# Paired indirect transfers wait for one landing and a fill, and GpSimd makes the experts' normalized rows

### What does this kernel compute?

```python
def _ffn(x, gate_w, gate_b, w1, b1, w2, b2):      # 8 experts, the 2 best of each token
    probs = softmax(einsum('bsd,ed->bse', x, gate_w) + gate_b)
    topk_vals, topk_idx = top_k(probs, 2)
    h = relu(einsum('bsd,edh->bseh', x, w1) + b1)         # 256 hidden units
    expert_out = einsum('bseh,eho->bseo', h, w2) + b2
    sel = take_along_axis(expert_out, topk_idx[..., None], axis=2)
    return sum(sel * topk_vals[..., None], axis=2)

def _attn(x, Wq, Wkv_down, Wk_up, Wv_up, Wo):     # 8 heads of 32
    q = x @ Wq.T; kv = x @ Wkv_down.T; k = kv @ Wk_up.T; v = kv @ Wv_up.T
    return softmax(q k^T / sqrt(32)) v @ Wo.T

x = x + 0.5 * _ffn(layernorm(x))                  # stage A
x = x + _attn(layernorm(x))                       # stage B
x = x + 0.5 * _ffn(layernorm(x))                  # stage C
```

### What does the change do?

Between two pairs GpSimd now fills a tile of 800 columns, and waits for the landing of the first transfer of the pair in front (each transfer of a pair has a semaphore of its own) where it waited for both. Readers still wait for both. The normalized rows of stages A and C are made by GpSimd where ScalarE made them; those of stage B stay on ScalarE. All wanted times of the plan have new values, and `PARTS` has a length for the rows on GpSimd and 3.3 in place of 2.5 for a pair.

```diff
...
-PERIOD, FIRST_B = 63.13, 306.72
-WANTED = {"norm": -127.24, "scaled": 40.38, "xT": 39.47, ("q", 0): -250.29, ("k", 0): 5.18, ("v", 0): 54.98,
-          ("v", 1): -13.77, ("q", 1): -143.65, ("k", 1): -160.17, "wo": 17.86}
-GROUP_GAP, MAX_PACE, S_FIRST, S_PACE, PV, ADD, SUM = 10.95, 8.34, -55.65, 6.64, -21.51, 20.92, 60.72
-A_LEAD, A_PACE, A_ROUTE, A_NORMS = 38.99, 16.09, 61.66, 6.02
-C_NORM, C_ROUTE, C_FIRST, C_PACE, C_GATHER = 103.6, 24.95, 22.51, 33.14, 325.7
-LOAD_AHEAD, W_AHEAD = -162.41, -47.49
-B_SHIFT = [-25.02, 86.3, -212.16, 16.52, 16.06, -100.68, 2.27, 18.71, -75.38, 28.32, 28.45, -57.8, 15.98, 3.91, 135.57, 122.22]
-A_SHIFT = [-208.77, -69.78, -15.45, -55.73, -16.27, 76.96, 38.74]
-C_SHIFT = [5.66, 55.45, 11.03, 72.97, -46.53, -297.85, 109.48]
-GAP = 4.4
+PERIOD, FIRST_B = 63.24, 53.17
+WANTED = {"norm": -319.87, "scaled": 132.48, "xT": 16.79, ("q", 0): -300.12, ("k", 0): 5.86, ("v", 0): 65.62,
+          ("v", 1): -78.65, ("q", 1): -3.02, ("k", 1): -339.01, "wo": 62.75}
+GROUP_GAP, MAX_PACE, S_FIRST, S_PACE, PV, ADD, SUM = 16.8, 9.64, -72.75, 13.8, -9.46, 29.43, 57.63
+A_LEAD, A_PACE, A_ROUTE, A_NORMS = 29.51, 16.36, 32.14, 36.12
+C_NORM, C_ROUTE, C_FIRST, C_PACE, C_GATHER = 102.88, 47.51, 51.31, 37.8, 429.62
+LOAD_AHEAD, W_AHEAD = -261.92, -10.84
+B_SHIFT = [-54.04, 37.03, -194.71, 29.62, 36.33, -293.05, -54.16, 32.35, -12.98, 32.71, 17.74, -47.25, 62.48, -28.85, 120.97, 135.13]
+A_SHIFT = [-425.22, -140.55, -64.2, -65.62, -28.05, 170.04, 6.9]
+C_SHIFT = [63.31, 54.34, 8.79, 59.91, -5.42, -173.66, 92.55]
+GAP = 3.8
...
     "norm": ((("DVE", 1.8), ("ACT", 0.45)), 0.0), "scaled": ((("DVE", 1.0), ("ACT", 1.4)), 0.0),
+    "rows": ((("DVE", 1.0), ("POOL", 1.9)), 0.0),
     "xT": ((("PE", 0.45), ("ACT", 0.48), ("DVE", 0.61)), 0.0), "xTf": ((("PE", 0.45), ("ACT", 0.48)), 0.0),
...
     "rank1": ((("PE", 0.3), ("DVE", 0.25)), 0.0), "gate": ((("DVE", 0.9),), 0.0),
-    "rank2": ((("PE", 1.0), ("DVE", 4.6)), 0.0), "scat": ((("POOL", 2.5),), 3.0),
+    "rank2": ((("PE", 1.0), ("DVE", 4.6)), 0.0), "scat": ((("POOL", 3.3),), 3.0),
     "xload": ((("SP", 0.48),), 4.8), "wload": ((("SP", 1.1),), 5.0),
...
     "y": ((("PE", 1.75), ("DVE", 0.65)), 0.0), "ystore": ((("SP", 0.48),), 4.2),
-    "gat": ((("POOL", 2.5),), 3.0), "comb": ((("DVE", 2.6),), 0.0), "store": ((("SP", 0.48),), 2.5),
+    "gat": ((("POOL", 3.3),), 3.0), "comb": ((("DVE", 2.6),), 0.0), "store": ((("SP", 0.48),), 2.5),
     "weights": ((("SP", 6.5),), 3.0), "b2": ((("PE", 1.9), ("ACT", 0.48)), 0.0), "cen": ((("PE", 2.0), ("DVE", 0.75)), 0.0),
...
         self.key, self.wanted, self.name = key, wanted, name
-        self.parts, self.lag = PARTS[name]
+        self.parts, self.lag = PARTS["rows" if name == "scaled" and key[0] != "B" else name]
         self.banks = GROUP if name in ("max", "rmax", "s") else 1
...
         ident = sb("ident", [P, P])
+        pause = sb("pause", [P, 800])
         ones = sb("ones", [P, P])
...
         y_out = [sem(f"y_out{i}") for i in range(YS_RING)]
-        gy_in = [sem(f"gy_in{i}") for i in range(Y_RING)]
-        scat_in = {s: [sem(f"scat_in{s}{i}") for i in range(XN_RING)] for s in "AC"}
+        gy_in = [[sem(f"gy_in{i}_{k}") for k in range(2)] for i in range(Y_RING)]
+        scat_in = {s: [[sem(f"scat_in{s}{i}_{k}") for k in range(2)] for i in range(XN_RING)] for s in "AC"}
         zero_in = {s: sem("zero_in" + s) for s in "AC"}
...
         def scattered(s, b):
-            return 32 * TILES * len([old for old in range(b % XN_RING, b + 1, XN_RING) if CHUNK_OF[s][old] != DENSE[s]])
+            return 16 * TILES * len([old for old in range(b % XN_RING, b + 1, XN_RING) if CHUNK_OF[s][old] != DENSE[s]])
...
                     for b in range(FIRST[c], FIRST[c] + CHUNKS[c]):
-                        sp.wait_ge(scat_in[s][b % XN_RING], scattered(s, b))
+                        for k in range(2):
+                            sp.wait_ge(scat_in[s][b % XN_RING][k], scattered(s, b))
                 if i >= XS_RING:
...
-            before = {step: old for old, step in zip(order["POOL"], order["POOL"][1:])}
+            indirect = [step for step in order["POOL"] if step[2] in ("scat", "gat")]
+            before = {step: old for old, step in zip(indirect, indirect[1:])}
...
                 old = before.get(at.step)
+                linked(pool.memset(pause[:], 0.0))
                 if old and old[2] == "scat":
...
                     b = FIRST[c] + t // TILES
-                    pool.wait_ge(scat_in[s][b % XN_RING], scattered(s, b) - 32 * (TILES - 1 - t % TILES))
+                    pool.wait_ge(scat_in[s][b % XN_RING][0], scattered(s, b) - 16 * (TILES - 1 - t % TILES))
                 if old and old[2] == "gat":
                     i = comb_turn[old[:2]]
-                    pool.wait_ge(gy_in[i % Y_RING], ring_count(i, Y_RING, 32 * TILES) - 32 * (TILES - 1 - old[3]))
+                    pool.wait_ge(gy_in[i % Y_RING][0], ring_count(i, Y_RING, 16 * TILES) - 16 * (TILES - 1 - old[3]))
...
                                             in_=xn[s][:, xn_place(s, b) + t % TILES, :], in_offset=None).then_inc(
-                        scat_in[s][b % XN_RING], 16)
+                        scat_in[s][b % XN_RING][k], 16)
...
                                             in_offset=bass.IndirectOffsetOnAxis(ap=pos[s, c % C_RING][:, k, t:t + 1], axis=0)).then_inc(
-                        gy_in[i % Y_RING], 16)
-
-            walk("POOL", {"add": add, "scat": scat, "gat": gat})
+                        gy_in[i % Y_RING][k], 16)
+
+            def scaled(at):
+
+                s, b = at.stage, at.index
+                pool.wait_ge(S["shift_done"], at.count("shift_done"))
+                if b >= XN_RING:
+                    old = b - XN_RING
+                    if CHUNK_OF[s][old] == DENSE[s]:
+                        pool.wait_ge(a_full, at.count("a_full", "xTf", index=old))
+                    else:
+                        for k in range(2):
+                            pool.wait_ge(scat_in[s][old % XN_RING][k], scattered(s, old))
+                for n in range(TILES):
+                    last = pool.tensor_scalar(xn[s][:, xn_place(s, b) + n, :], X[:, b % X_RING, n, :], rstd[s][:, n:n + 1],
+                                              shift[s][:, n:n + 1], ALU.mult, ALU.add)
+                last.then_inc(S["rows_done"], 1)
+
+            walk("POOL", {"scaled": scaled, "add": add, "scat": scat, "gat": gat})
...
                 act.wait_ge(S["mv_done"], at.count("mv_done"))
-                wait(act, S["xn_done"], at.count("xn_done", "scaled", index=at.index - 1))
+                made = "xn_done" if at.stage == "B" else "rows_done"
+                wait(act, S[made], at.count(made, "scaled", index=at.index - 1))
                 chain(act.activation(rstd[at.stage][:], veps[at.stage][:], ACT.Ln))
...
-                s, b = at.stage, at.index
+                b = at.index
                 act.wait_ge(S["shift_done"], at.count("shift_done"))
-                if s != "B" and b >= XN_RING:
-                    old = b - XN_RING
-                    if CHUNK_OF[s][old] == DENSE[s]:
-                        act.wait_ge(a_full, at.count("a_full", "xTf", index=old))
-                    else:
-                        act.wait_ge(scat_in[s][old % XN_RING], scattered(s, old))
-                if s == "B":
-                    wait(act, d_full, at.count("d_full", "xT", index=b - 1))
+                wait(act, d_full, at.count("d_full", "xT", index=b - 1))
                 for n in range(TILES):
-                    last = act.activation(xn[s][:, xn_place(s, b) + n, :], X[:, b % X_RING, n, :], ACT.Identity,
-                                          bias=shift[s][:, n:n + 1], scale=rstd[s][:, n:n + 1])
+                    last = act.activation(xn["B"][:, n, :], X[:, b % X_RING, n, :], ACT.Identity,
+                                          bias=shift["B"][:, n:n + 1], scale=rstd["B"][:, n:n + 1])
                 last.then_inc(S["xn_done"], 1)
...
                 t = (b - FIRST[CHUNK_OF[s][b]]) * TILES
-                dve.wait_ge(gy_in[i % Y_RING], ring_count(i, Y_RING, 32 * TILES))
+                for k in range(2):
+                    dve.wait_ge(gy_in[i % Y_RING][k], ring_count(i, Y_RING, 16 * TILES))
                 for k in range(2):
```

More of the change, by code:

```diff
@@ L677 @@
     "xn_done": {"scaled": 1},
+    "rows_done": {"scaled": 1},
     "lg_done": {"top1": 1},
@@ L693 @@
 COUNTED_ON = {"d_full": "PE", "a_full": "PE", "d_done": "DVE", "a_done": "ACT", "hi_done": "ACT", "rden_done": "ACT", "r_full": "PE", "r_done": "DVE", "r_summed": "ACT", "log_done": "ACT",
-              "mv_done": "DVE", "rstd_done": "ACT", "shift_done": "DVE", "xn_done": "ACT", "lg_done": "DVE", "ex_done": "ACT", "m2_done": "DVE",
+              "mv_done": "DVE", "rstd_done": "ACT", "shift_done": "DVE", "xn_done": "ACT", "rows_done": "POOL", "lg_done": "DVE", "ex_done": "ACT", "m2_done": "DVE",
```

(5 more changed lines are left out.)

### What does the profiler show before the change?

One profiled execution on the slowest core, in us unless ns is written; L12 is line 12 of the kernel. 1 busy time (PEld: TensorE's weight loads), 2 busy tenths in 40 slices (PEclk: granted clock), 3 DMA queues, 4 the chain that ended last, 5 costly groups with the idle time before them and its releaser, 6 DMA issues.

```text
span 1298.5 us, 25565 instructions
## 1 busy us (share of the span) xinstructions
PE 1177.9 (91%) x8142; PEld 777.1 (60%) x8142; DVE 698.0 (54%) x2254; ACT 959.0 (74%) x2383; POOL 469.2 (36%) x528
## 2 busy tenths in 40 slices
PE   7899898988999899899999879999799999999784
PEld 4566574765566557566656555665565457656563
DVE  5773455466675444546663356636457626464144
ACT  4368577678699878788978767888778988796421
POOL 2024234334334433413433344343333442243343
PEclk9969996999899999899989988999899989999977
DMA  7254562754554166457456545646551145656751
GB/s 263 84 187 124 168 203 77 235 166 121 158 167 143 50 195 188 123 162 233 126 177 185 150 133 147 183 130 192 156 168 50 44 142 157 209 165 195 237 175 51
DMA packets 159880, 202.03 MB, mean 156 GB/s; under 512 B 16938, under 2 KB 103426, under 8 KB 159747
## 3 DMA queue, kind: packets, MB, share of 16 engines
q1 hardware_dynamic: 144196, 168.90, 42.3%
q0 software_dynamic: 15360, 31.49, 8.4%
q10 hardware_dynamic: 192, 0.02, 0.0%
HBM read 152.50 MB, written 47.84 MB: 154 GB/s over the span
## 4 chain that ended last, share of the span: by engine, by line
DMA 41%; PE 18%; POOL 15%; issue 14%; ACT 5%; DVE 5%; SPq 1%; POOLq 0%; DVEq 0%; ACTq 0%
PE psum L1577 17%; DMA Y<-results_A,posA 13%; DMA slots_C<-xnC,posC 10%; DMA slots_A<-xnA,posA 9%; POOL Y L1109 8%; DMA Y<-results_C,posC 7%; POOL slots_C L1089 4%; POOL slots_A L1089 3%; ACT probs L1182 2%; DVE neg_m L1531 2%; ACT psum L1191 2%; DMA results_C<-ys 1%; DVE X L1496 1%; SPq L991 1%; DMA wt<-packed 1%
## 5 line engine op out<-in xcount | busy, mean ns | idle before, releaser
L1577 PE MATMUL psum<-nat 32*128 32x512 f32 x2048 | 397.4, 676 | 19.3 <-DVE xT_l L1378 6.5
L1531 DVE TENSOR_REDUCE neg_m<-psum 128x1 f32<-128x512 f32 x512 | 316.5, 681 | 182.8 <-PE psum L1577 182.6
L1191 ACT ACTIVATE psum<-psum,neg_m 128x512 f32<-128x512 f32 x512 | 341.3, 684 | 40.1 <-DVE neg_m L1531 39.6
L1182 ACT ACTIVATE probs<-psum 128x512 f32<-128x512 f32 x512 | 266.8, 633 | 47.8 <-PE psum L1577 47.4
L1577 PEld LDWEIGHTS psum<-nat 32*128 32x128 f32 x2048 | 147.7, 194 | 121.7 <-issue 33.3
L1089 POOL DMA_INDIRECT slots_A<-xnA,posA x120 | 116.8, 974 | 250.4 <-DMA slots_A<-xnA,posA 125.0
L1109 POOL DMA_INDIRECT Y<-results_C,posC x120 | 114.6, 955 | 206.7 <-DMA Y<-results_C,posC 138.4
L1577 PE MATMUL psum<-wt,hg 128*128 128x128 f32 x1296 | 169.3, 285 | 18.3 <-DVE ys L1511 9.9
L1577 PEld LDWEIGHTS psum<-wt,hg 128*128 128x128 f32 x1296 | 158.0, 198 | 45.8 <-ACT psum L1191 12.0
L1577 PEld LDWEIGHTS psum<-xg_T,wt 128*128 128x128 f32 x1296 | 157.6, 193 | 43.9 <-ACT probs L1182 12.3
L1109 POOL DMA_INDIRECT Y<-results_A,posA x120 | 114.3, 952 | 191.6 <-DMA Y<-results_A,posA 161.6
(11 more groups left out here) (189 smaller groups left out, 1294.5 us busy)
## 6 DMA issues: line engine op xcount, KB each, us to landing
wt<-packed SPq DMA_DIRECT2D x324, 320.0 KB, 3.5
xs<-slots_A SPq DMA_DIRECT2D x36, 256.0 KB, 4.2
results_A<-ys SPq DMA_DIRECT2D x36, 256.0 KB, 3.8
xs<-slots_C SPq DMA_DIRECT2D x36, 256.0 KB, 4.8
results_C<-ys SPq DMA_DIRECT2D x36, 256.0 KB, 3.7
X<-in_L_attn_x_dram SPq DMA_DIRECT2D x16, 256.0 KB, 8.5
out_dram<-X SPq DMA_DIRECT2D x16, 256.0 KB, 2.3
packed<-probs SPq DMA_DIRECT2D x1, 2560.0 KB, 9.0
```

Of the source, the lines that this page charges most:

```text
L1182: act.activation(probs[:, kt, j, :], at.banks()[j][:], ACT.Exp).then_inc(a_done, 1)
L1191: act.activation(at.banks()[j][:], at.banks()[j][:], ACT.Exp, bias=neg_m[:, g, n, j:j + 1], accum_out=sums[:, g, n, j:j + 1]).then_inc(S[" ...
L1531: V_.tensor_reduce(neg_m[:, g, n, j:j + 1], at.banks()[j][:], AX.X, ALU.max, negate=True).then_inc(S["r_done"], 1)
L1577: return nc.tensor.matmul(dst, w, m, start=start, stop=stop)
```

### What were the times without the change?

| | |
|---|---|
| time, median of 3 runs (lowest to highest) | 1306.56 us (1295.76 to 1309.6) |
| the profiled execution: time, span | 1300.34 us, 1298.5 us |
| mean granted TensorE clock | 0.937 |
| busy: TensorE, ScalarE, VectorE, GpSimd | 1177.9, 959.0, 698.0, 469.2 us |
| HBM read, written | 152.50 MB, 47.84 MB |
| chain that ended last: DMA, TensorE, GpSimd, issue | 41%, 18%, 15%, 14% |

### What was expected?

The prediction took TensorE to bound most of the kernel and GpSimd's last gathers to set its end. It summed 1306.6 - 10 (tail pairs) - 5 (last scatters) - 4 (ScalarE) = 1287 us, range 1264 to 1309.

### Did it help?

New time over old: 0.960, so faster.

The changed kernel takes 1250.5 us (median of 4 runs, 1242.2 to 1259.9) beside 1302.4 us for the kernel before on the same chip: a ratio of 0.960, 95% interval 0.950 to 0.970. The forecast was 1287 us with a range of 1264 to 1309.

What follows compares the result with a forecast made beforehand.

Steps and rivals of the forecast that it cites:

- bring chunks forward: Middle of the kernel: 240 pairs save GpSimd 190 us, letting the plan start chunks earlier; counted as zero, TensorE being busy there.
- thirteen pairs at the end: Tail, where GpSimd issues the last gathers: 13 pairs, each 0.8 us shorter, give 10 us.
- the last scatters: Scatters of the last routed chunk, awaited by TensorE (15.8 us of its waits): may give 5 us more.
- The pair's own price: GpSimd's indirect transfers: a pair should take about 3.3 us where it took 4.1 us, with a fill of 0.75 us.
- the steady wait: Between pairs on GpSimd: of 1.83 us idle until both landed, about 0.6 us is left, covered by the fill.
- ScalarE's relief: Rows of two stages leave ScalarE, 64 us of 959; 4 us counted, from TensorE's some 47 us of waits on ScalarE.
- strongest way to the other side: New order idles TensorE 2% more mid-kernel, or transfers limit pairs and rows delay gathers: 1322 us; slower by over 1%: 0.12.

Runs made afterwards that it cites:

- run 1332: Not a run label: TensorE had run 1332 matmuls from 400 to 600 us in the kernel before; with the new wait alone it ran 1410.

### Why was the prediction wrong?

**The main cause.** The gain comes from the shorter wait between pairs of indirect transfers, over the whole length of the kernel. Put alone into the kernel before, with its order of work kept, that wait (one landing and a fill) takes it from 1302.9 to 1231.5 us (ratio 0.944, interval 0.938 to 0.950). Taken out of the changed kernel alone, it takes it from 1250.5 to 1446.1 us (ratios of 0.960 and 1.110 to the kernel before). That second number is too large for the old wait: GpSimd then waited for two semaphores in turn, and its pairs stood at least 4.23 us apart where they stand 3.76 us apart in the kernel before. The other two parts of the change give no such gain: with the new wait in both and ScalarE making the rows, the new order took 33 us more than the old one, and moving the rows made a difference too small to measure or near it.

**The step that failed: "bring chunks forward, which I count as zero because the middle is TensorE's".** I had computed that the pairs save GpSimd about 190 us over the kernel, and then took only 10 us of it, for thirteen pairs at the end, and 5 us for the last scatters, because TensorE was busy 188 of 200 us in the middle. But a high busy share doesn't say that the engine alone sets the pace. The page before hinted at the answer in its chain of waits: DMA 41%, TensorE 18%, GpSimd 15%, with the landings of scatters and gathers at 39% of the chain. GpSimd issued for 462 us and stood 541 us waiting for landings, 1003 of 1298 us in one serial row. With the new wait alone, TensorE's idle time fell from 120.6 to 79.7 us, and it ran 1410 matmuls in the stretch from 400 to 600 us, where it had run 1332 in the same order. So that row had held TensorE up in the middle as well. The forecast's direction, faster, was right, but mostly through the term that it had set to zero.

**A term that was missing: the clock.** Of the 55 us between the two profiled executions, 25 us are idle time of TensorE and 30 us are busy time, with 8142 matmuls in both. The mean granted clock went from 0.937 to 0.953, and busy time times clock is nearly equal: 1177.9 x 0.937 = 1104 and 1147.8 x 0.953 = 1094. With the new wait alone it is 1152.1 x 0.959 = 1105, with 26 us less busy time beside 41 us less idle time. The sum had no such term. How large it is varies: the four executions of the changed kernel had clocks of 0.937 to 0.953 and the profiled one the highest, those of the kernel before had 0.929 to 0.942, and those with the new wait alone 0.959 to 0.965. Nor does less idle time always bring it: with the new wait and the new order, but ScalarE making the rows, TensorE was idle only 90 us and its clock was 0.936, with 9 us less busy time than before. The Trainium skill, "TensorE: Matmul & The Clock Gate", section "What's actually happening", says that the clock is throttled by default and activity releases it. The traces here agree between the extremes, from a clock of 0.885 with TensorE busy 85% of the span (the new order with both landings awaited) to 0.959 with 94% (the new wait alone in the old order).

**The pair's own price was right at its best, and too good on average for the tail.** The forecast had 3.3 us for a pair, from 4.1. The trace has 3.26 us where the first landing is in time. But from 1240 us on there were twelve pairs and not thirteen, and the eleven distances between them have a mean of 4.27 us before and 3.78 us after, which gives 5.5 us and not 10. The fill was estimated at 0.75 us and took 0.78 us. For the scatters of the last routed chunk 5 us were forecast; TensorE's waits for reads of their slots fell from 15.8 to 7.5 us, and what of that shortened the kernel was not isolated.

**The size of what is saved was judged by the steady wait alone.** With two fills in place of one, a quarter of the pairs stood 4.12 us apart or less, no better than the 3.85 us of the kernel before. That kernel still took 1260.5 us (ratio 0.974, 0.966 to 0.982). So of the new wait's gain of 0.056, 0.030 hangs on the shorter distance, and 0.026, what remains, is put down to not waiting for a second landing that is late (some 39 and 34 us of 1302.9). The split is a subtraction across two sets of runs on two chips, each ratio known to about 0.007. The time from issue to landing of a gather ranged from 2.4 to 6.6 us before.

**ScalarE's relief: 4 us forecast, none shown in the old order.** Moving 128 operations from ScalarE to GpSimd, with the new wait and the old order, took 1226.5 us (ratio 0.949, 0.942 to 0.956) beside a ratio of 0.944 (0.938 to 0.950) without. In the new order the same move went from 0.972 to 0.960, with overlapping intervals. The forecast took 64 us off ScalarE; its busy time fell by 47 us. TensorE's waits on ScalarE did fall, from 47 to 41 us, but they fell as far with the new wait alone and the rows still on ScalarE. That there was little to fear from 55 us of rows on GpSimd was right.

**The new order was a loss where it was compared cleanly, not a neutral part.** The forecast's strongest way to the other side named it, and it did happen, but hidden under a larger gain. With ScalarE making the rows and the new wait in both, the new order takes 1264.4 us and the old one 1231.5 us on the same chip. With GpSimd making them the ratios are 0.960 and 0.949, whose intervals overlap, so there the loss isn't shown. With both landings awaited and no fill, the new order takes 1442.3 us (rows on ScalarE) or 1446.1 us (rows on GpSimd), but how much of that is the order's is not shown: the old order never ran with that way of waiting, in which the closest pairs stand 0.47 us further apart. One long wait was seen: in the kernel of 1446.1 us TensorE stood 94.5 us for stage C's rows, which GpSimd makes behind its waiting pairs. But with those rows on ScalarE the kernel took as long, so it isn't the cause by itself. That a fixed order drawn for 3.8 us between pairs suffers when it meets longer ones is my reading, and only argued.

### What carries over to other kernels?

Before a saving off the busiest engine is counted as zero, add up the issues and the waits for landings of the queue that serializes them: where that row comes near the span, and the chain of waits runs through it, it is a second bound, and a shorter link pays along the whole kernel. Allow for a share of the clock when TensorE's holes close, and expect it to vary. And when a change bundles a mechanism with a new plan, run the mechanism in the old plan: here the mechanism alone has a ratio of 0.944 (0.938 to 0.950), and the bundle 0.960 (0.950 to 0.970). When a wait is put back, check that it costs what it did: here, with two semaphores waited for in turn in place of one, the closest pairs stood 4.23 us apart in place of 3.76 us.

### What did the runs show of the hardware?

An indirect transfer of 128 rows of 512 bytes keeps GpSimd for 0.95 to 0.98 us, with 0.30 us between two, and a scatter lands 2.2 us after its issue at the earliest, with a median of 2.3 us and a maximum of 5.5 us in the kernel before. The Trainium skill, "DMA: Bandwidth & Descriptors", section "Anatomy of one DMA — SWDGE (gpsimd) path", fits 2.0 us plus the bytes over 436e3 per us; an estimate by that page for 64 KB is 2.15 us. This trace agrees with the earliest landings; the later ones came in a kernel whose other transfers ran beside them. That a pair starts before the second transfer in front has landed did no harm here: with the new wait alone the median landing of a scatter is 2.3 to 2.4 us, and that of a gather 3.0 us where it was 3.4 us.

With the fills some small operations of VectorE take longer. With the new wait alone the casts below have a median of 184 ns and a maximum of 1566 ns, and a mean of 489 ns, where the kernel before had a mean of 201 ns and a maximum of 423 ns (min/median/max, first and last start):

```profile
L1555 DVE CAST neg_hl<-neg_m x32: 181/184/1566, 103.9 to 1133.9; 128x16 fp32r<-128x16 f32 x32
```

In the three kernels without a fill the mean of these casts is 187 to 211 ns, in the five with one it is 411 to 531 ns. The two sorts differ in the pace of the pairs as well, and the longest cast outlasts a fill of 0.78 us, so whether the fills alone do it is not shown.

VectorE's largest group didn't change (681 and 684 ns for its 512 reductions), and its busy time rose by 24 us in all, with no cost that shows. The Trainium skill, "SBUF — State Buffer", section "Who interferes with whom", says that casts and tensor-scalar operations of VectorE can take the port pair that it shares with GpSimd, as an exclusive lock, and that reductions never do. The trace agrees on both: the casts above, and a tensor-scalar operation of 128x4 whose mean went from 171 to 473 ns, took longer, and the reductions did not.

Waiting for two semaphores in turn, where one wait for both landings would do, shows in GpSimd's timeline. The idle time before a scatter whose pair in front landed early was 2.02 us with two waits and 1.55 us with one (distances of 4.23 to 4.26 and 3.76 to 3.78 us between the closest pairs), at the same median landing of 2.3 us. What takes the time was not looked into.

It was not tried whether the fill is needed at all.
